# Moving the softmax normalisation of layer 0's attention from GpSimd to VectorE

### Which function is being tuned?

```python
q = apply_rope(rms_norm(q, q_norm_scale), positions)
k = apply_rope(rms_norm(k, k_norm_scale), positions)
logits = jnp.einsum('btkgh,bskh->bkgts', qg * ATTN_SCALE, k)
logits = jnp.where(mask[None, None, None], logits, jnp.finfo(logits.dtype).min)
probs = jax.nn.softmax(logits, axis=-1)
enc = jnp.einsum('bkgts,bskh->btkgh', probs, v).reshape(B, T, N, H)
return jnp.einsum('btnh,nhd->btd', enc, out_kernel)
```

### What does the change do?

The function normalise leaves GpSimd's program, with its two calls in each step. VectorE does the same four multiplications of a unit (two of 128x128 and two of 128x256, float32, in place in SBUF): two behind the reciprocals of query tile 0, two behind those of tile 1. The semaphore p_recip, on which GpSimd waited, is now waited on by VectorE itself; TensorE waits on p_norm as before.

```diff
@@ GpSimd
-                def normalise(e, t):
-                    y = e % 2
-                    wait(p_recip, 2 * e + t + 1)
-                    pool.sem_inc(passed_pool, 1)
-                    for k in range(2):
-                        a = smx[:, y, k, t * P:t * P + (t + 1) * P]
-                        nc.gpsimd.tensor_scalar(a, a, ri0[:, y, 2 * t + k:2 * t + k + 1], None,
-                                                ALU.mult).then_inc(p_norm.handle, 1)
-
...
                         if 0 < u < U0:
                             norms_and_rope(u, (0,))
-                        if 0 <= u - 2 < U0:
-                            normalise(u - 2, 0)
                         if 0 < u < U0:
                             norms_and_rope(u, (1,))
-                        if 0 <= u - 2 < U0:
-                            normalise(u - 2, 1)
...
@@ VectorE, invert_sums(e, t)
                     nc.vector.reciprocal(ri0[:, y, 2 * t:2 * t + 2], sm0[:, y, 2 * t:2 * t + 2])\
                         .then_inc(p_recip.handle, 1)
+                    wait(p_recip, 2 * e + t + 1)
+                    for k in range(2):
+                        a = smx[:, y, k, t * P:t * P + (t + 1) * P]
+                        nc.vector.tensor_scalar(a, a, ri0[:, y, 2 * t + k:2 * t + k + 1], None,
+                                                ALU.mult).then_inc(p_norm.handle, 1)
```

### What does the profiler show before the change?

One profiled execution on the slowest core, in us unless ns is written; L12 is line 12 of the kernel. 1 busy time (PEld: TensorE's weight loads), 2 busy tenths in 40 slices (PEclk: granted clock), 3 DMA queues, 4 the chain that ended last, 5 costly groups with the idle time before them and its releaser, 6 DMA issues.

```text
span 2907.8 us, 71372 instructions
## 1 busy us (share of the span) xinstructions
PE 2443.3 (84%) x22569; PEld 1832.6 (63%) x22569; DVE 2207.0 (76%) x5869; ACT 1649.0 (57%) x4985; POOL 1511.2 (52%) x1916
## 2 busy tenths in 40 slices
PE   3688888898888988989889888898888988888987
PEld 2367665676655856667566676566665676656766
DVE  7787777877778686877868768687787877778777
ACT  3674446735477354763647536585456744467454
POOL 2583347733477244862458524584346833478334
PEclk6899999999999999999999999999999999999999
DMA  6100100001000100001000010000100001000010
GB/s 237 62 5 9 49 5 13 5 20 38 14 4 5 30 27 17 1 9 30 24 17 5 5 30 24 17 5 5 42 12 17 5 9 48 6 13 5 18 40 9
DMA packets 60850, 68.14 MB, mean 23 GB/s; under 512 B 6505, under 2 KB 53226, under 8 KB 60043
## 3 DMA queue, kind: packets, MB, share of 16 engines
q1 hardware_dynamic: 60430, 63.07, 7.0%
HBM read 46.20 MB, written 16.85 MB: 22 GB/s over the span
## 4 chain that ended last, share of the span: by engine, by line
PE 39%; DVE 20%; issue 19%; POOL 11%; ACT 6%; DVEq 1%; POOLq 0%; ACTq 0%; DMA 0%; SPq 0%
PE banks L722 9%; PE banks L723 9%; PE banks L724 9%; POOL arena L1250 5%; PE banks L777 2%; DVE small L1462 2%; POOL farena L1304 2%; PE banks L967 2%; POOL arena L1266 2%; ACT arena L1130 2%; DVE arena L1373 1%; DVE arena L1348 1%; DVE xs L1338 1%; ACT arena L1113 1%; DVE hf L1337 1%
## 5 line engine op out<-in xcount | busy, mean ns | idle before, releaser
L1304 POOL TENSOR_TENSOR farena<-farena 128x256 f16<-128x256 f32 x352 | 239.9, 683 | 528.2 <-ACT farena L1197 528.2
L1295 POOL TENSOR_TENSOR arena<-arena 128x1024 f16<-128x1024 f32 x128 | 272.6, 2130 | 336.6 <-ACT arena L1146 336.6
L1250 POOL TENSOR_SCALAR arena<-arena,small 128x128 f32<-128x128 f32 (+1 forms) x512 | 393.7, 781 | 99.3 <-DVE small L1388 99.3
L723 PE MATMUL banks<-htl,whi 128*128 128x256 f16 x1536 | 427.5, 278 | 0.0
L722 PE MATMUL banks<-hth,whi 128*128 128x256 f16 x1536 | 426.9, 278 | 0.0
L724 PE MATMUL banks<-hth,wlo 128*128 128x256 f16 x1536 | 426.8, 278 | 0.0
L1188 ACT ACTIVATE farena<-banks 128x256 f32<-128x256 f32 x352 | 134.3, 381 | 323.3 <-PE banks L724 272.3
L1139 ACT ACTIVATE arena<-banks 128x1536 f32<-128x1536 f32 x128 | 185.5, 1449 | 216.9 <-PE banks L975 216.9
L1266 POOL TENSOR_TENSOR arena<-arena 128x384 f32<-128x384 f32 x258 | 259.0, 1004 | 54.5 <-DVE arena L1361 54.4
L1130 ACT ACTIVATE arena<-arena,small 128x128 f32<-128x128 f32 (+1 forms) x512 | 277.3, 555 | 0.0
L722 PE MATMUL banks<-whi,hth 128*128 128x512 f16 (+2 forms) x644 | 224.5, 355 | 30.0 <-PEq L582 29.4
(11 more groups left out here) (223 smaller groups left out, 8145.5 us busy)
## 6 DMA issues: line engine op xcount, KB each, us to landing
arena<-in_wall_dram SPq DMA_DIRECT2D x16, 730.0 KB, 6.1
gate<-gates_dram SPq DMA_DIRECT2D x32, 256.0 KB, 3.3
stacks<-vl SPq DMA_DIRECT2D x48, 128.0 KB, 2.4
qst<-stacks SPq DMA_DIRECT2D x128, 48.0 KB
kst<-stacks SPq DMA_DIRECT2D x128, 48.0 KB
xin<-in_x_dram SPq DMA_DIRECT2D x18, 256.0 KB, 2.7
stacks<-q1h SPq DMA_DIRECT2D x32, 128.0 KB, 2.4
out_dram<-xs SPq DMA_DIRECT2D x16, 256.0 KB, 2.9
```

The costliest lines, as they stand in the source:

```text
L723: nc.tensor.matmul(dst, lhs[0], rhs[1], start=False, stop=False, skip_group_check=skip)
L1250: nc.gpsimd.tensor_scalar(a, a, ri0[:, y, 2 * t + k:2 * t + k + 1], None, ALU.mult).then_inc(p_norm.handle, 1)
L1295: nc.gpsimd.tensor_tensor(p1l[:, y, 0:1024], p1[:, y, 0:1024], p1h[:, y, 0:1024], ALU.subtract).then_inc(lo_pool.handle, 1)
L1304: nc.gpsimd.tensor_tensor(fl[:, z, :], fa[:, (n - 1) % 3, :], fh[:, z, :], ALU.subtract)\
```

### How long did it take before?

| | before |
|---|---|
| median of 3 runs | 2907.49 us (2905.22 to 2907.88) |
| the profiled execution | 2909.59 us, span 2907.8 us |
| TensorE busy | 2443.3 us (84%) |
| VectorE (DVE) busy | 2207.0 us (76%) |
| ScalarE (ACT) busy | 1649.0 us (57%) |
| GpSimd (POOL) busy | 1511.2 us (52%) |
| mean granted clock of TensorE | 0.95 |

### What did the forecast say?

VectorE was to set the pace in layer 0's attention, needing 8.6 to 9.3 us a step against 8.75: over 128 steps 19 us faster to 70 us slower, less some 10 us. Predicted 2920 us, between 2868 and 2972.

### What happened to the run time?

Slower: a run takes 0.65% more time than it did.

| | before | after |
|---|---|---|
| median | 2907.68 us (2905.22 to 2909.77, 4 runs) | 2928.41 us (2924.99 to 2930.05, 4 runs) |
| span of the profiled execution | 2907.8 us | 2928.3 us |
| VectorE busy | 2207.0 us | 2375.4 us |
| GpSimd busy | 1511.2 us | 1127.4 us |

The kernel became slower: ratio 1.0065, 95% interval 1.0053 to 1.0077, or 20.7 us.

A forecast was written before the change was run, and what follows sets the result against it.

The forecast's parts named there:

- GpSimd would stop setting the pace and VectorE take it over: Layer 0's attention: without its four multiplications GpSimd no longer holds TensorE; VectorE needs 8.6 to 9.3 us a step.
- the steps which also carry layer norms and routing would pay most: Layer 0's attention: VectorE sets the pace most of all in these steps; no separate size given.
- The prices of single multiplications: VectorE, layer 0's attention: wide 0.41 us undisturbed, median 0.66 and up to 1.17 us there; narrow estimated at 0.27 us.
- The disturbed step as a whole: The four multiplications on VectorE: about 2.1 us a step if the wide pair is disturbed, against 1.4 us undisturbed.
- the disturbance would come from GpSimd's sum of tile 1: Tile 1's pair comes right behind the rotation products, when GpSimd starts the rotation's sum; SBUF collision called likely.
- The relief for VectorE's other work: VectorE's other SBUF work meets GpSimd less often; some 10 us taken off the total.
- The way to the other side: The four run undisturbed while VectorE waits for ScalarE; a step falls 0.3 us, about 2870 us; faster had chance 0.36.
- The disturbed one: Wide pair disturbed: VectorE needs 9.3 us a step against 8.75, 70 us slower over 128 steps; slower had chance 0.50.
- a row in which tile 1's pair stands in the chain on GpSimd: Layer 0's attention before: tile 1's two multiplications take 2.28 us of the chain; TensorE's turning of P starts 0.05 us later.

### Why was the prediction right?

The main cause of the 20.7 us: with all four multiplications VectorE has hardly any idle time left in layer 0's attention (it is busy 68.6 of 70 us), and tile 1's pair takes 1.38 us of it instead of 0.61 us, because it runs into GpSimd's sum of the rotation products. With that sum made to wait for the pair, and nothing else changed, the kernel took 2881.3 us instead of 2928.4, which is 28 us less than before the change. A second way, the pair 0.6 us later in VectorE's list, gave 2882.9 us.

The time of 2928.4 us lies 8 us above the 2920 that were predicted, and inside the range of 2868 to 2972. The direction and the mechanism were right; that the number came so near is in part luck, as said below.

- That GpSimd would stop setting the pace and VectorE take it over was right. VectorE's busy time in 70 us of this stage rose from 57.9 to 68.6 us, GpSimd's fell from 60.0 to 34.6 us, and VectorE's share of the chain that ended last went from 20% to 36%.
- That the steps which also carry layer norms and routing would pay most was right: five of them took 48.36 us instead of 46.41, while five plain ones, without that work, took 40.59 instead of 41.65. The former had too little idle time on VectorE for the new work (5.95 us for 6.33).
- The prices of single multiplications were near. A narrow one (128x128, tile 0) was put at 0.27 us, and a pair took 0.48 us. A wide one (128x256, tile 1) was put at 0.41 us undisturbed, and a pair took 0.61 us; disturbed at 0.66 us, and a disturbed pair took 1.38 us. The disturbed step as a whole was put at about 2.1 us, though these prices add up to 1.86 us, and 1.86 us is what its two pairs took (2.1 us needs 1.17 us, the longest on record, for one of the wide ones).
- That the disturbance would come from GpSimd's sum of tile 1, which starts as VectorE's rotation products end, was right as well, and in the run that keeps them apart the pair fell to 0.62 us. It is not a mutual slowdown: the sum took 0.99 us in the collision and 1.00 us without it, while the first multiplication took 1.12 us instead of 0.34. The Trainium skill, "SBUF — State Buffer", section "Who interferes with whom", says that tensor_scalar can run in a mode that takes the port pair shared with GpSimd, and that whoever issues first has the pair for the whole instruction while the other is blocked; this trace agrees, with those 1.12 us behind a sum that had begun 0.02 us earlier. The traces do not show the port or the mode itself.
- The relief for VectorE's other work, put at some 10 us, was four times as large: added up group by group, its other instructions took 42 us less than before the change. The layer norm's multiplications by per-partition scalars, from which the prices were taken, account for 11.5 us of it. Their median of 0.66 us was read as that of this stage, but half of those 32 lie outside it.
- The way to the other side, some 2870 us if the four ran undisturbed, was real: with the sum waiting, so that they do, the kernel took 2881.3 us.

The luck is this. The 2920 us lie between two outcomes. The disturbed one, which came true in 112 of the 128 wide pairs, had been put at 70 us slower, less 10 us for the relief, so at some 2967 us. Two of its terms were too dear: 128 steps of 2.1 us are 269 us, where the multiplications kept VectorE busy for 229 us, and the relief was 42 us and not 10. With both put right, the same sum over a mean step gives some 12 us faster, not 20.7 us slower. A mean step does not show what the step kinds do: the plain steps gained 0.2 us each and the loaded ones lost 0.4 us.

The prediction added up what the two tiles cost on VectorE and did not ask what each is worth on GpSimd, where they differ. It had started from a row in which tile 1's pair stands in the chain on GpSimd. But with tile 0's pair alone moved the kernel took 2862.4 us, and with tile 1's alone 2908.6 us, about the 2909.4 of before. Tile 0's pair on VectorE took 0.48 us in 120 of 128 cases, where GpSimd took 1.19. While it is on GpSimd, TensorE's turn waits for it: in 70 us its weight loads waited 7.7 us for GpSimd's multiplications before, 6.9 us with tile 1's pair moved and 2.2 us with tile 0's. Tile 1's pair added to that costs 66 us.

Some things stay open. Of the 20.7 us, 8 x 1.5 = 12 us lie in the fifteen steps from the first to the last unit of each of the eight pairs of batches; some 1 us a pair, 7 us in all, lies between the last of these steps and the first of the next pair (219.7 against 220.7 us), and was not followed to its place. And of the 86 us by which the multiplications became shorter when the sum waited, 47 us came back: some 30 us went into other VectorE instructions, which became longer, and what took the rest was not isolated.

### What carries over to other kernels?

When work moves to an engine that is 83% busy in its stage, set the idle time it has there against the work it gets, step kind by step kind: here the mean hid that the plain steps gain and the loaded ones lose. Ask what the other engine does at the moment at which the moved instruction will start: an SBUF-to-SBUF operation on VectorE can be held up until GpSimd's instruction is nearly done (here 1.12 us instead of 0.34 beside a sum with 0.97 us to go), and a wait or a place 0.6 us later in the list may be worth more than the move. Try the parts of a change one by one; here one half gained 47 us and the other half, added to it, lost 66 us.

### What did the runs show of the hardware?

GpSimd is slower than VectorE at this operation by a factor of 2.5 to 3: a pair of 128x256 float32 multiplications took 1.83 us there as a rule and 0.61 us on VectorE undisturbed, a pair of 128x128 ones 1.19 and 0.48 us.

The time that a VectorE instruction spends held up by GpSimd's work counts as its busy time in the profile, so it looks like work: the same multiplication shows 1.12 us behind the sum and 0.34 us without it. Not every VectorE instruction is held up. With tile 1's pair moved 0.6 us later in the changed kernel's list, the 128x512 remainder of the encoded values, which has one input in PSUM, mostly started 0.03 to 0.05 us behind GpSimd's sum and took 0.69 us, the same as with no sum beside it. A 128x512 remainder with both inputs in SBUF took 1.2 us when it started 0.34 us behind that sum, in the kernel whose sum waits for the pair, and 0.69 us otherwise.
